# Edge scores of the four-head graphs: edges on partitions instead of nodes' lines, with masks and sums on VectorE

### What is the reference?

```python
s_self = jnp.einsum('hno,ho->hn', feats, a_self)
s_neigh = jnp.einsum('hno,ho->hn', feats, a_neigh)
z = s_self[:, edge_row] + s_neigh[:, edge_col]
e = jnp.where(z > 0, z, LEAKY_ALPHA * z) * adj_val[None, :]   # then a softmax over each owner's edges
...
e = jax.nn.leaky_relu(s_src[src] + s_dst[dst], NEG_SLOPE)     # the second layer's, no weight
```

### What was edited?

The two four-head graphs use a new class, `EdgeMatches`; the one-head graph keeps `EdgeScores`. Each chunk of 128 edges becomes the weight of its products, so that edges lie on partitions from the start: three products with the whole neighbours' table (100 columns, added up in PSUM), and one with the owner tile's table (12 columns), side by side in 112 columns; four chunks are 448 columns of a bank. VectorE multiplies them by a mask (25 columns by the neighbour's tile, 3 of ones) and sums the 28 products of each head. The mask is made for five rows at once. The edges' tile numbers are no longer loaded beside the places (500 of 1780 KB for five rows); the fold, ScalarE's copies of blocks and the closing turns and additions are gone. The four banks go round by row.

```diff
+class EdgeMatches:
+    LOAD = 5
...
+    def sync(self, sp):
...
+                    for f in range(2):
+                        sp.dma_start(self.lanes[:, k % 2, f, :],
+                                     broadcast(rows[2 * f, k * self.LOAD * PLACES:(k + 1) * self.LOAD * PLACES])).then_inc(self.came[k % 2], 16)
...
+        for s in range(self.steps + 3):
+            q = s - 3
+            if q >= 0:
+                v.wait_ge(self.dve_kept, q + 1)
+                v.tensor_reduce(self.e_all[:, 4 * q:4 * q + 4, :], self.kept[:, q % 2, :].rearrange("p (j c h) -> p j h c", j=4, h=heads),
+                                AX.X, ALU.add).then_inc(self.dve_sum, 1)
+            if s < self.steps:
+                k, at = s // load, slice(s % load * PLACES, (s % load + 1) * PLACES)
+                if s % load == 0:
...
+                    of = [128, 4 * load, TILES]
+                    v.tensor_tensor(self.mask[:, k % 2, :, 0:TILES], b.row_no[:, 0:TILES].unsqueeze(1).to_broadcast(of),
+                                    self.tile_of[:, 4 * load * k:4 * load * (k + 1)].unsqueeze(2).to_broadcast(of),
+                                    ALU.is_equal).then_inc(self.dve_mask, 1)
+                    v.wait_ge(self.came[k % 2], 32 * (k // 2 + 1))
+                if s >= 2:
+                    v.wait_ge(self.pe_row, s - 1)
+                v.tensor_scalar(self.hot_n[:, s % 2, :], self.lanes[0:ROWS, k % 2, 0, at], b.line[0:ROWS, :], None, ALU.is_equal).then_inc(self.dve_hot, 1)
+                v.tensor_scalar(self.hot_o[:, s % 2, :], self.lanes[0:ROWS, k % 2, 1, at], b.line[0:ROWS, :], None, ALU.is_equal).then_inc(self.dve_hot, 1)
+            q = s - 2
+            if 0 <= q < self.steps:
...
+                v.wait_ge(self.pe_row, q + 1)
...
+                of = [128, 4 * (TILES + 3), heads]
+                v.tensor_tensor(self.kept[:, q % 2, :].rearrange("p (c h) -> p c h", h=heads),
+                                ps[:, self.banks[q % 4], 0:4 * self.wide].rearrange("p (c h) -> p c h", h=heads),
+                                self.mask[:, k % 2, at, :].rearrange("p j c -> p (j c)").unsqueeze(2).to_broadcast(of), ALU.mult).then_inc(self.dve_kept, 1)
+            yield
...
+    def tensor(self, e):
...
+                bank = self.banks[s % 4]
+                e.reg_load(tiles, self.g["tile"][0:1, 4 * s:4 * s + 4])
+                e.wait_ge(self.dve_hot, 2 * s + 2)
+                if s >= 4:
+                    e.wait_ge(self.dve_kept, s - 3)
+                for j in range(4):
+                    edges = slice(128 * j, 128 * j + 128)
+                    for m in range(3):
+                        e.matmul(ps[:, bank, j * wide:j * wide + found], lhsT=self.hot_n[:, s % 2, edges], rhs=self.nbr3[:, m, 0:found],
+                                 start=m == 0, stop=m == 2)
+                    tile = e.snap(tiles[j], min_val=0, max_val=TILES)
+                    last = e.matmul(ps[:, bank, j * wide + found:(j + 1) * wide], lhsT=self.hot_o[:, s % 2, edges],
+                                    rhs=self.own3[:].rearrange("p t m h -> p (t m h)")[:, bass.ds(tile * each, each)], start=True, stop=True)
+                last.then_inc(self.pe_row, 1)
...
-            scores = EdgeScores(b, c, arena, g, own3, nbr3, heads, e_all, banks)
+            scores = (EdgeMatches if heads == HG else EdgeScores)(b, c, arena, g, own3, nbr3, heads, e_all, banks)
```

More of the change, by code:

```diff
@@ L1502, in scalar, with __init__, vector @@
         yield
+class EdgeMatches:
+    LOAD = 5
+    def __init__(self, b, ctx, arena, g, own3, nbr3, heads, e_all, banks):
+        self.b, self.g, self.own3, self.nbr3, self.heads, self.e_all, self.banks = b, g, own3, nbr3, heads, e_all, banks
+        self.steps, self.each, self.found = ERS, 3 * heads, TILES * heads
+        self.wide = self.found + self.each
+        self.lanes = arena.take([128, 2, 2, self.LOAD * PLACES], BF16)
+        self.hot_n = arena.take([ROWS, 2, PLACES], BF16)
+        self.hot_o = arena.take([ROWS, 2, PLACES], BF16)
+        self.mask = arena.take([128, 2, 4 * self.LOAD, TILES + 3], BF16)
+        self.kept = arena.take([128, 2, 4 * self.wide])
+        self.tile_no = arena.take([128, CHUNKS], I32)
+        self.tile_of = arena.take([128, CHUNKS])
+        self.ready, self.dve_mask, self.dve_hot = b.sem(ctx, "sc_ready"), b.sem(ctx, "sc_dve_mask"), b.sem(ctx, "sc_dve_hot")
+        self.dve_kept, self.dve_sum, self.pe_row = b.sem(ctx, "sc_dve_kept"), b.sem(ctx, "sc_dve_sum"), b.sem(ctx, "sc_pe_row")
+        self.ended = b.sem(ctx, "sc_ended")
+        self.came = [b.sem(ctx, f"sc_came{i}") for i in range(2)]
+        self.ends = 1 if g["w"] is None else 2
+    def sync(self, sp):
+        rows = self.g["rows"]
+        for s in range(self.steps + 4):
+            if s % self.LOAD == 0 and s < self.steps:
+                for k in ((0, 1) if s == 0 else (s // self.LOAD + 1,)):
+                    if k * self.LOAD >= self.steps:
+                        continue
+                    if k >= 2:
+                        sp.wait_ge(self.dve_hot, 2 * (k - 1) * self.LOAD)
+                    for f in range(2):
+                        sp.dma_start(self.lanes[:, k % 2, f, :],
+                                     broadcast(rows[2 * f, k * self.LOAD * PLACES:(k + 1) * self.LOAD * PLACES])).then_inc(self.came[k % 2], 16)
+            yield
+    def vector(self, v):
+        b, ps, heads, load = self.b, self.b.ps, self.heads, self.LOAD
+        v.memset(self.mask, 1.0).then_inc(self.ready, 1)
+        v.tensor_scalar(self.tile_no, self.g["nbr"][:], 7, None, ALU.arith_shift_right).then_inc(self.ready, 1)
+        v.wait_ge(self.ready, 2)
+        v.tensor_copy(self.tile_of, self.tile_no).then_inc(self.ready, 1)
+        v.wait_ge(self.ready, 3)
+        for s in range(self.steps + 3):
[7 more added lines that the diff above has]
+                if s % load == 0:
+                    if k >= 2:
+                        v.wait_ge(self.dve_kept, (k - 1) * load)
+                    of = [128, 4 * load, TILES]
[9 more added lines that the diff above has]
+            if 0 <= q < self.steps:
+                k, at = q // load, slice(q % load * 4, q % load * 4 + 4)
+                v.wait_ge(self.pe_row, q + 1)
+                v.wait_ge(self.dve_mask, k + 1)
+                if q >= 2:
+                    v.wait_ge(self.dve_sum, q - 1)
+                of = [128, 4 * (TILES + 3), heads]
+                v.tensor_tensor(self.kept[:, q % 2, :].rearrange("p (c h) -> p c h", h=heads),
+                                ps[:, self.banks[q % 4], 0:4 * self.wide].rearrange("p (c h) -> p c h", h=heads),
+                                self.mask[:, k % 2, at, :].rearrange("p j c -> p (j c)").unsqueeze(2).to_broadcast(of), ALU.mult).then_inc(self.dve_kept, 1)
+            yield
+        e_all = self.e_all
+        v.wait_ge(self.dve_sum, self.steps)
+        v.scalar_tensor_tensor(out=e_all, in0=e_all, scalar=0.2, in1=e_all, op0=ALU.mult, op1=ALU.max).then_inc(self.ended, 1)
+        if self.g["w"] is not None:
+            v.wait_ge(self.ended, 1)
+            v.tensor_tensor(e_all, e_all, self.g["w"].unsqueeze(2).to_broadcast([128, CHUNKS, heads]), ALU.mult).then_inc(self.ended, 1)
+        yield
+    def tensor(self, e):
+        ps, each, found, wide = self.b.ps, self.each, self.found, self.wide
+        tiles = [e.alloc_register(f"score_tile_t{self.b.count}_{j}") for j in range(4)]
+        for i in range(self.steps + 4):
+            s = i - 1
+            if 0 <= s < self.steps:
+                bank = self.banks[s % 4]
[12 more added lines that the diff above has]
+                last.then_inc(self.pe_row, 1)
+            yield
+    def scalar(self, a):
+        for i in range(self.steps + 4):
+            yield
```

### Where does the old version spend its time?

One profiled execution on the slowest core, in us unless ns is written; L12 is line 12 of the kernel. 1 busy time (PEld: TensorE's weight loads), 2 busy tenths in 40 slices (PEclk: granted clock), 3 DMA queues, 4 the chain that ended last, 5 costly groups with the idle time before them and its releaser, 6 DMA issues. The chain is left out here.

```text
span 5089.0 us, 59501 instructions
## 1 busy us (share of the span) xinstructions
PE 4047.7 (80%) x16785; PEld 2371.3 (47%) x16786; DVE 3027.7 (59%) x6470; ACT 1311.8 (26%) x3826; POOL 2052.7 (40%) x1988
## 2 busy tenths in 40 slices
PE   3579999789899999559599945655888898842995
PEld 2445555345565565347344422444444444422662
DVE  9843333356666666576588955555446777762334
ACT  4213333101222222142100233433103443320221
POOL 0057666200366656120000266775123666624005
PEclk9789999899999999779799977766658999875996
DMA  5132222343123223210244022333442333343223
GB/s 149 50 118 68 55 60 54 95 148 111 50 80 86 81 80 77 38 31 1 63 144 144 6 86 84 101 100 81 144 148 58 91 91 88 90 102 114 64 64 86
DMA packets 205642, 430.84 MB, mean 85 GB/s; under 512 B 51451, under 2 KB 123455, under 8 KB 204840
## 3 DMA queue, kind: packets, MB, share of 16 engines
q0 software_dynamic: 90240, 214.88, 16.1%
q1 hardware_dynamic: 115110, 212.47, 13.0%
HBM read 382.44 MB, written 44.63 MB: 84 GB/s over the span
## 5 line engine op out<-in xcount | busy, mean ns | idle before, releaser
L1740 PE MATMUL ps<-arena 128*125 128x260 f32 (+1 forms) x2640 | 840.3, 461 | 312.9 <-DVE arena L1703 164.7
L1679 POOL DMA_INDIRECT arena<-table,low x880 | 871.7, 991 | 430.8 <-issue 257.9
L1740 PEld LDWEIGHTS ps<-arena 128*125 128x125 f32 x2640 | 535.0, 222 | 609.6 <-issue 348.3
L1703 DVE TENSOR_TENSOR arena<-arena,ps 125x260 f32 (+1 forms) x1320 | 558.0, 423 | 307.6 <-DVE arena L1703 156.4
L1679 POOL DMA_INDIRECT arena<-table,pack x440 | 455.0, 1034 | 686.5 <-DVE arena L1717 491.1
L818 POOL DMA_INDIRECT records_got<-records,pack x440 | 429.4, 976 | 410.8 <-POOLq L672 241.1
L1758 ACT ACTIVATE arena<-arena,ex 128x64 f32<-128x64 f32 (+1 forms) x1320 | 407.4, 388 | 269.3 <-DMA arena<-table,low 212.7
L2108 PE MATMUL ps<-w,xts 128*125 128x512 f32 x800 | 396.3, 618 | 0.0
L1479 PE MATMUL ps<-arena 100*128 100x512 f32 (+1 forms) x496 | 296.0, 681 | 25.1 <-DVE arena L1428 24.8
L1717 DVE TENSOR_TENSOR arena<-arena,ex 128x1024 f32<-128x1024 f32 (+1 forms) x220 | 210.1, 955 | 107.7 <-DMA arena<-table,low 107.7
L2163 DVE SCALAR_TENSOR_TENSOR shift<-sq,offset 125x1 f32<-125x1 f32 x200 | 32.3, 161 | 401.4 <-ACT junk L2133 401.4
(11 more groups left out here) (475 smaller groups left out, 6768.3 us busy)
## 6 DMA issues: line engine op xcount, KB each, us to landing
arena<-edge_rows SPq DMA_DIRECT2D x88, 640.0 KB
arena<-edge_rows SPq DMA_DIRECT2D x54, 512.0 KB, 4.5
arena<-edge_rows SPq DMA_DIRECT2D x44, 500.0 KB
w<-in_moe_w SPq DMA_DIRECT2D x32, 512.0 KB, 13.0
arena<-table,low POOLq DMA_INDIRECT x880
sorted_rows<-zeros SPq DMA_DIRECT2D x1, 8250.0 KB
xin<-sorted_rows SPq DMA_DIRECT2D x64, 128.0 KB, 2.0
made<-yo SPq DMA_DIRECT2D x64, 128.0 KB, 1.7
```

The costliest lines, as they stand in the source:

```text
L1679: p.indirect_dma_start(self.got[:, s % RING, j, :], None, self.table[:, :], bass.IndirectOffsetOnAxis(ap=self.g["nbr"][:, k:k + 1], axis=0 ...
L1703: v.tensor_tensor(acc_k, acc_k, ps[0:ROWS, self.bank(k), 0:width], ALU.add).then_inc(self.dve_acc, 1)
L1740: e.matmul(ps[0:ROWS, self.bank(4 * u + j), 0:width], lhsT=self.sel[:, u % 3, j, :], rhs=self.msg[:, u % 3, j, :], start=True, stop=True). ...
```

### How fast was the old version?

| what | value |
| --- | --- |
| profiled execution | 5090.71 us, span 5089.0 us |
| TensorE busy | 4047.7 us (80%) |
| VectorE busy | 3027.7 us (59%) |
| ScalarE busy | 1311.8 us (26%) |
| GpSimd busy | 2052.7 us (40%) |
| mean granted TensorE clock | 0.871 |
| scores of the first graph | from about 985 to 1250 us of the span |
| scores of the second graph | from about 2536 to 2812 us |

### What happened to the run time?

Run time stayed within half a per cent, down by 0.14%.

| | before | after |
| --- | --- | --- |
| median of 39 runs | 5089.28 us | 5082.44 us |
| ratio to before, 95% interval | | 0.9986 [0.9981, 0.9992] |
| profiled execution | 5090.71 us | 5073.19 us |
| first score stage (first query product to the start of the softmax) | 286.9 us | 258.2 us |
| second score stage (first product of the moments to the start of the softmax) | 294.6 us | 328.8 us |

What follows compares the result with a forecast made beforehand. TensorE was taken to set the pace before, with VectorE filling the second graph's slot afterwards. First graph about -22, second 0 to +11, closing work about 4 us saved per graph: about -24, giving 5066 us, range 5022 to 5118.

Steps and rivals of the forecast that it cites:

- 22 us gained in the first graph's scores: First graph's score stage: the slot falls from about 7.1 to about 6.5 us over 37 slots, about -22 us.
- 5 to 6 lost in the second's: Second graph's score stage: its slot stays or grows by half a us, 0 to +11 us over 22 slots.
- 4 saved at the end of each: End of each four-head graph's scores: dropping the closing copies, turns and additions saves about 4 us per graph.
- VectorE's sum: New row on VectorE: summing 448 elements was put at about 0.60 us, as 480 took 0.66.
- VectorE's row: New row on VectorE: comparisons 0.54, masked product 0.62, sum 0.60 and a fifth of a mask 0.12, 1.88 us.
- The old row: VectorE's row before the change: two comparisons 0.27 apart and a select of 0.74, put at 1.36 us.
- the second graph's slot: Five rows and one moment tile, 12.3 us; five rows add 2.6 to VectorE, which then fills 12.3 to 12.8.
- A row on TensorE: Sixteen small bf16 products with weight loads: 1.0 to 1.5 us a row against 1.69, gaining 0.2 to 0.7 us.
- the slot of three rows: First graph, with little other VectorE work: the slot was to fall from about 7.1 to about 6.5 us.
- The dropped loads: First graph: edge rows' loads lose 500 of 1780 KB per five rows, named as a help without its own figure.
- The other side: VectorE runs nothing ahead: 220 rows cost 1.9 us instead of 1.69, +46 less 8, 5127 us; no chance of its own.

### Why was the prediction wrong?

The forecast was 5066 us, 23 us faster; measured were 5082.44 us, 7 us faster. The size was wrong, and the sign was right only by luck. The forecast added up 22 us gained in the first graph's scores, 5 to 6 lost in the second's and 4 saved at the end of each. In the traces the two score stages, from the first product of the work beside them to the softmax, changed by -28.7 and +34.2 us: together they grew by 5.5. As far as one trace of each shows, that the kernel was faster all the same came from stages whose code did not change. In the traced executions the softmax and the sums of the one-head graph alone took 658.8 us in place of 679.3. Why is open; the 39 runs of the changed kernel themselves spread over 26 us.

**The main cause: VectorE's sum took 0.95 us where 0.60 was priced.** The forecast took the price from an old reduction of 480 words that lasted 0.66 us. That one read PSUM at every fourth word; the new one reads SBUF at every fourth word (the four heads lie side by side). With the products of a head stored side by side, the only edit, the same sum took 0.62 us and the kernel 5009.11 us in place of 5082.44. The score stages became 66 us shorter, of the 73 us that 220 sums times 0.33 us make: VectorE sets the pace of both score stages after the change. The Trainium skill has this under "Advanced Engine Details and Errata", "SBUF Cachelines": SBUF serves lines of 16 bytes, and a read that comes to a new line with each access pays. The trace agrees: words 16 bytes apart cost 0.33 us more per 448. Only steps of 4 and 16 bytes were run, so at which step the charge begins is not shown. "PSUM Cachelines" in the same page of the Trainium skill has lines of 8 bytes. A read of PSUM by VectorE with the same step of 16 bytes showed no cost here, 0.616 us against 0.617.

**VectorE's row was therefore 2.16 us and not 1.88.** The other terms of the new row were right: comparisons 0.27 apart, the masked product 0.62, the mask 0.67 for five rows. With the sum repaired a row took 1.71 us, and 2.3 with a mask, 1.82 in the mean. The old row was put too high: two comparisons 0.27 apart and 0.74 for picking out the lines make 1.28 us and not 1.36. Five rows thus add 3.0 us and not 2.6, which takes the second graph's slot to 12.8 us, the upper end of what was forecast.

**The second graph lost 34 us where between 7 lost and 4 gained were forecast, its shorter end included.** The argument was sound, that VectorE fills the slot of about 12.3 us that TensorE set before; VectorE was indeed busy 49.07 of 50 us. With 0.35 us more in each of five rows the slot came to 14.4 us (the 110 sums, 21.8 slots from first to last, start between 2511.1 and 2824.5 us). With the sum repaired the stage took 294.8 us, against 294.6 before the change: no loss and no gain. With the change in the second graph alone the kernel took 5127.12 us, slower by 0.84%.

**The first graph gained 28.7 us where 26 were forecast, its shorter end included, in spite of the dear sum.** Here a second term was off, the other way. A row on TensorE was put at 1.0 to 1.5 us, scaled from fp32 transposes; it takes 0.64 at the full clock, and 1.1 in a stretch at half of it. TensorE, busy 48 of 50 us before, is at 34 and no longer sets the pace. The forecast cut the slot of three rows from 7.1 to 6.5 us, which is 0.2 us a row; with the sum repaired the stage took 226.3 us against 286.9, a gain of 61. With the change in the first graph alone, and the dear sum in it, the kernel took 5059.74 us. The two errors were of opposite sign and partly hid each other.

**The smaller terms.** The closing copies, turns and additions were put at 4 us a graph. The last of the old selections by tile ended at 1248.80 us and the step after the additions began at 1253.81, 5 us later; after the change that gap is gone. The dropped loads were named as a help without a figure: with them put back, into a buffer that nothing reads, the kernel took 5092.43 us, 10 more. VectorE's waits for edge rows at the head of the two stages grew by 10.4 us, which is about that.

**The other side did not come about as told.** It was feared that two buffers would let VectorE run nothing ahead, so that each row would cost its time on VectorE, and that the kernel would take 5127 us. VectorE's time did set the pace, but through the dear sum and not through waits: VectorE was busy 240.42 of the 245 us in which it scored the first graph, so it hardly ever waited.

```profile
983.00:1228.00 245.00, 168.71 (x1888) 122.81 (x1888) 240.42 (x485) 13.95 (x19) 13.85 (x15) 0.77 0.35 120
```

What stays open, beside the stages that did not change: the old kernel's VectorE waited 19 times for edge rows, 64.4 us, in the first graph, and the new one with the same bytes only twice. The old kernel's loads were also held back by a later reader of the tile numbers, which may be why; this was not tried.

### What carries over to other kernels?

When work moves from TensorE to VectorE beside other work, price each VectorE piece by a row with the same memory and the same step between words, not only the same count: a sum over words 16 bytes apart in SBUF took 0.95 us, half as much again as the 0.62 over neighbours. Where the producer reads PSUM, as here, it may do the turning for nothing (0.62 us either way), so let it write in the order in which the next reader wants the words. And judge each stage by the engine that has slack there: the same code gained 29 us beside work that left VectorE idle for 20 of 50 us and lost 34 beside work that left it 9. And when the total comes out near the forecast, compare the stages with their own forecasts first: here the total moved the right way while the changed stages together did not.

### What did the runs show of the hardware that was not expected?

Sixteen bf16 products of 100 and 12 columns, each with a weight load of 128 columns, took 0.64 us at the full clock, 0.04 us each. The Trainium skill, "TensorE: Matmul & The Clock Gate", "Back-to-back issue gap", gives about 81 ns for pairs of a weight load and a product of 128 columns. No product here has 128 columns, so this is no direct test; for the narrower ones of this case the measured 40 ns decide.

TensorE's granted clock fell in both score stages, where it now waited for VectorE, to between 0.61 and 0.86 of full speed in windows of 50 us where it had been 0.9 to 1.0, a mixture of its two levels, 1.2 and 2.4 GHz. Little of that can be seen in the time. With the sum shortened the two stages gave back 66 of the 73 us taken off VectorE, at a clock still between 0.62 and 0.93 in the first stage and at 0.76 in a window of the second; in the first stage VectorE then waited 5.9 us for products, where it had waited 0.7. The lowest window after the change, then the lowest and the highest of the first stage with the shortened sum, then that wait (us, times, longest):

```profile
985.00:1035.00 50.00, 32.05 (x380) 25.45 (x378) 49.25 (x97) 1.35 (x2) 12.46 (x13) 0.61 0.45 153
```

```profile
985.00:1035.00 50.00, 36.25 (x420) 28.08 (x418) 48.27 (x112) 2.03 (x3) 10.33 (x11) 0.62 0.53 175
1135.00:1185.00 50.00, 35.93 (x454) 25.99 (x455) 49.11 (x120) 3.75 (x5) 0.00 (x0) 0.93 0.32 117
```

```profile
DVE arena L1567 <- PE ps L1606: 5.9, 5, 2.1
```
